# One expert step deeper, gate transpose first, and the second half of mixed outputs scaled by VectorE

**Trace summary.** How to read it: one execution, slowest core, us unless ns; L and a number is a source line. 1 busy time by engine, 2 the same in 40 slices (tenths; PEclk the granted TensorE clock), 3 DMA queues, 4 the chain that set the end, 5 groups by cost and what they waited for, 6 DMA issues and landing times.

```text
span 654.8 us, 16198 instructions
## 1 busy us (share of the span) xinstructions
PE 585.2 (89%) x4033; PEld 400.3 (61%) x4033; DVE 366.2 (56%) x1438; ACT 392.3 (60%) x1306; POOL 359.3 (55%) x409
## 2 busy tenths in 40 slices
PE   3799889898899887985899999999999989998996
PEld 1366556565666555632677778788778767443554
DVE  4589688888888777554423323333333323551686
ACT  2588678777777777331055556666556555773443
POOL 4124576766767666563035555555555555345992
PEclk9799799999999999696999999999999999997999
DMA  8994234444344433394436666666566555425998
GB/s 271 303 295 154 104 147 162 158 158 156 148 155 148 156 145 146 146 325 177 112 107 194 196 192 197 175 182 182 170 171 171 171 155 153 136 92 220 410 409 276
DMA packets 65288, 123.16 MB, mean 188 GB/s; under 512 B 10032, under 2 KB 44208, under 8 KB 65200
## 3 DMA queue, kind: packets, MB, share of 16 engines
q1 hardware_dynamic: 48032, 78.08, 38.3%
q0 software_dynamic: 13056, 39.86, 16.5%
q10 hardware_dynamic: 4112, 4.19, 2.0%
HBM read 58.49 MB, written 63.60 MB: 186 GB/s over the span
## 4 chain that ended last, share of the span: by engine, by line
PE 68%; issue 10%; ACT 8%; DVE 7%; another core or an unknown queue 2%; ACTq 2%; DMA 1%; POOL 1%; DVEq 0%; POOLq 0%; SPq 0%
PE pS L880 15%; PE pS L673 8%; PE pS L895 8%; PE pO L808 5%; PE pQV L787 4%; PE pS L713 4%; PE pQV L689 2%; PE pQV L866 2%; PE pO L770 2%; PE pT L753 2%; PE pT L779 2%; PE pO L689 2%; PE pT L866 2%; ACT w L541 2%
## 5 line engine op out<-in xcount | busy, mean ns | idle before, releaser
L458 POOL DMA_INDIRECT ys<-gsh,dst x144 | 138.3, 961 | 154.2 <-ACT gsh L606 113.1
L429 POOL DMA_INDIRECT xs<-xg,posi x128 | 124.4, 972 | 71.2 <-DVE posi L1001 37.0
L880 PE MATMUL pS<-w,after_a 128*128 x512 | 133.8, 384 | 2.0 <-ACT after_a L588 1.8
L880 PEld LDWEIGHTS pS<-w,after_a 128*128 128x128 f32 x512 | 87.2, 190 | 12.2 <-issue 4.8
L895 PE MATMUL pS<-w,after_a 128*128 x256 | 77.5, 385 | 0.0
L605 ACT CAST dst<-xg 128x1 int32 x128 | 24.5, 192 | 78.7 <-PE pS L895 46.0
L787 PE MATMUL pQV<-w 128*128 128x512 f32 x128 | 64.8, 631 | 0.5 <-ACT w L524 0.5
L673 PE MATMUL pS<-x2T_all,ws 128*128 128x512 f32 x112 | 55.9, 653 | 9.9 <-issue 7.6
L1202 DVE COPY after_a<-pO 128x128 f32<-128x128 f32 x72 | 21.0, 292 | 78.0 <-PE pO L885 64.3
L606 ACT ACTIVATE gsh<-pS,xg 128x256 f32<-128x256 f32 x128 | 60.8, 475 | 0.2 <-issue 0.2
L1202 DVE COPY after_a<-pT 128x128 f32<-128x128 f32 x72 | 21.0, 292 | 68.2 <-PE pT L885 54.4
(11 more groups left out here) (197 smaller groups left out, 1201.9 us busy)
## 6 DMA issues: line engine op xcount, KB each, us to landing
xg<-xs SPq DMA_DIRECT2D x128, 160.0 KB
ys<-gsh SPq DMA_DIRECT2D x32, 512.0 KB
w<-ys SPq DMA_DIRECT2D x32, 512.0 KB, 15.5
w<-in_L_ffn_W ACTq DMA_DIRECT2D x1, 4096.0 KB
out<-xall SPq DMA_DIRECT2D x32, 128.0 KB, 2.0
xall<-in_L_attn_X SPq DMA_DIRECT2D x1, 3072.0 KB, 13.9
xs<-padrow SPq DMA_DIRECT2D x32, 80.0 KB
xg<-xs SPq DMA_DIRECT2D x32, 80.0 KB
```

What stands on the lines that cost most here:

```text
L429: pool.indirect_dma_start(out=xs, out_offset=bass.IndirectOffsetOnAxis(ap=posi[:, a.r8, k:k + 1], axis=0), in_=xr[:, a.r8, :], in_offset=N ...
L458: pool.indirect_dma_start(out=ys, out_offset=bass.IndirectOffsetOnAxis(ap=dst[:, j % 8:j % 8 + 1], axis=0), in_=y[:, j % 8, :], in_offset= ...
L880: last = pe.matmul(pS[a.b][:, 0:2 * F], xgT[:, a.b, k, :], w13_of(e, k), start=(k == 0), stop=(k == KC - 1))
```

**Old kernel.**

| | before |
|---|---|
| time of 3 runs | 652.37 us (650.07 to 658.76) |
| profiled execution, its time | 656.49 us |
| profiled execution, span | 654.8 us |
| TensorE busy | 585.2 us (89%) |
| ScalarE busy | 392.3 us (60%) |
| VectorE busy | 366.2 us (56%) |
| GpSimd busy | 359.3 us (55%) |
| first up projection of the uniform tiles | 326.97 us from the start |
| end of the last scaling | 593.8 us from the start |

**Task.**

```python
x = x + attention(layernorm(x), Wq, Wv, q_norm_w, v_norm_w)
xf = layernorm(x).reshape(T, D)                  # T = 4096, D = 256
scores = softmax(xf @ Wg); weights, indices = top_k(scores, 4)
for e in range(32):
    xg = xf[tokens routed to e]
    out = (silu(xg @ W1[e]) * (xg @ W3[e])) @ W2[e]     # W1, W3: 256 x 128, W2: 128 x 256
    y[those tokens] += out * weight
x = x + y + shared_expert(xf)
```

**Patch.** The pipeline becomes one step deeper: the gate transpose moves from tile i-2 to tile i-3 and stands ahead of the up projection in TensorE's order, and the down projection and the output scaling move from tile i-3 to tile i-4. In mixed tiles ScalarE scales the first half alone, and VectorE scales the second half with a `tensor_scalar` and its own semaphore `y2_done`, on which the scatter, the loads and TensorE wait as well. The staging buffers of the second expert are laid out anew: 3 for the up weights and 6 for the down weights in place of 4 for both. VectorE reads an expert's number once for each tile in place of twice. A line that adds `y2_done` to the list of semaphores is cut here.

```diff
@@ -91,6 +91,9 @@
     def column(j, h=0):
         return P + 2 * (j - NU) + h if mixed(j) else j
 
+    def mixed_among(n):
+        return max(n - NU, 0)
+
     def load_count(j):
         return sum(32 if mixed(i) else 16 for i in range(j % 8, j + 1, 8))
 
@@ -210,15 +213,12 @@
         geT = after_a[:, 1024:1280].rearrange("p (b f) -> p b f", b=2)
         y = gsh[:].rearrange("p b f t -> p (b f t)").rearrange("p (b c) -> p b c", b=8)
 
-        def second(j):
-            n = (j - NU) % 4
-            return x2T_all[:, n % 2, n // 2 * 3 * D:(n // 2 + 1) * 3 * D]
-
-        def w13_second(j, k):
-            return second(j)[:, k * 2 * F:(k + 1) * 2 * F]
+        def w13_second(j):
+            return x2T_all[:, 0, (j - NU) % 3 * KC * 2 * F:((j - NU) % 3 + 1) * KC * 2 * F]
 
         def w2_second(j):
-            return second(j)[:, KC * 2 * F:KC * 2 * F + D]
+            return x2T_all[:, 1, (j - NU) % 6 * D:((j - NU) % 6 + 1) * D]
+
         dst = sb("dst", [P, 8], I32)
         parts_a = w13[:].rearrange("p e k n f -> p (e k n f)").rearrange("p (b k c) -> p b k c", b=16, k=TOP_K)
         parts_b = arena.rearrange("p (b k c) -> p b k c", b=8, k=TOP_K)
@@ -340,6 +340,7 @@
             block_at = [sp.alloc_register(f"block_at{n}") for n in range(4)]
             for j in range(NJ):
                 wait(sp, S["y_done"], j - 7)
+                wait(sp, S["y2_done"], mixed_among(j - 7))
                 if j == PADS_BY:
                     sp.wait_ge(S["padded"], 16 * E)
                 if mixed(j):
@@ -455,6 +456,7 @@
             pool.wait_ge(S["ys_zeroed"], 16 * ZC)
             for j in range(NJ):
                 pool.wait_ge(S["y_done"], j + 1)
+                wait(pool, S["y2_done"], mixed_among(j + 1))
                 pool.indirect_dma_start(out=ys, out_offset=bass.IndirectOffsetOnAxis(ap=dst[:, j % 8:j % 8 + 1], axis=0),
                                         in_=y[:, j % 8, :], in_offset=None).then_inc(y_out[j % 8], 16)
 
@@ -590,22 +592,21 @@
                     wait(act, S["hb_ps"], a.t + 1)
                     wait(act, S["ge_done"], a.t - 1)
                     act.activation(sge[:, a.b, :], pS[a.b][:, 0:F], ACT.Silu).then_inc(S["sge_done"], 1)
-                if (a := tile_of(3)) is not None:
+                if (a := tile_of(4)) is not None:
                     wait(act, S["y_ps"], a.t + 1)
                     wait(act, y_out[a.r8], 16 * (a.t // 8))
                     if mixed(a.t):
                         e = [expert_of(a, h) for h in range(2)]
                         for h in range(2):
                             act.copy(dst[h * HB:(h + 1) * HB, a.r8:a.r8 + 1], xg[h * HB:(h + 1) * HB, a.r8, bass.ds(e[h] + DST, 1)])
-                        act.activation(y[0:HB, a.r8, :], pS[2 + a.b][0:HB, 0:D], ACT.Copy, scale=xg[0:HB, a.r8, bass.ds(e[0] + D, 1)])
-                        act.activation(y[HB:P, a.r8, :], pS[2 + a.b][HB:P, 0:D], ACT.Copy, scale=xg[HB:P, a.r8, bass.ds(e[1] + D, 1)]
+                        act.activation(y[0:HB, a.r8, :], pS[2 + a.b][0:HB, 0:D], ACT.Copy, scale=xg[0:HB, a.r8, bass.ds(e[0] + D, 1)]
                                        ).then_inc(S["y_done"], 1)
                     else:
                         e = expert_of(a)
                         act.copy(dst[:, a.r8:a.r8 + 1], xg[:, a.r8, bass.ds(e + DST, 1)])
                         act.activation(y[:, a.r8, :], pS[2 + a.b][:, 0:D], ACT.Copy, scale=xg[:, a.r8, bass.ds(e + D, 1)]
                                        ).then_inc(S["y_done"], 1)
-            pipelined(NJ, 3, expert_step)
+            pipelined(NJ, 4, expert_step)
 
             def copy_parts(t):
                 wait(act, S["parts_sum"], t + 1)
@@ -846,10 +847,10 @@
             pe.wait_ge(S["gsh_done"], FC * NPRE)
             pe.wait_ge(S["z_done"], QT * NPRE)
 
-            number = [pe.alloc_register(f"expert{n}") for n in range(4)]
+            number = [pe.alloc_register(f"expert{n}") for n in range(8)]
 
             def expert_of(a):
-                return nc.s_assert_within(pe.snap(number[a.r4]), 0, E - 1, skip_runtime_bounds_check_because="the table holds experts 0 .. E-1 only")
+                return nc.s_assert_within(pe.snap(number[a.r8]), 0, E - 1, skip_runtime_bounds_check_because="the table holds experts 0 .. E-1 only")
 
             def w13_of(e, k):
                 return w13[:, bass.ds(e, 1), k, :, :].rearrange("p a n f -> p (a n f)")
@@ -859,12 +860,16 @@
 
             def expert_step(tile_of):
                 if (a := tile_of(0)) is not None:
-                    pe.reg_load(number[a.r4], erow[0:1, column(a.t):column(a.t) + 1])
+                    pe.reg_load(number[a.r8], erow[0:1, column(a.t):column(a.t) + 1])
                     pe.wait_ge(loaded[a.r8], load_count(a.t))
                     wait(pe, S["xT_done"], a.t - 1)
                     for g in range(KC):
                         last = pe.transpose((pT0, pQV)[a.b][:, g * P:(g + 1) * P], xg[:, a.r8, g * P:(g + 1) * P], ident[:])
                     last.then_inc(S["xT_ps"], 1)
+                if (a := tile_of(3)) is not None:
+                    wait(pe, S["ge_done"], a.t + 1)
+                    wait(pe, S["gT_done"], a.t - 1)
+                    pe.transpose((pT1, pO)[a.b][:, 0:P], ge[:, a.b, :], ident[:]).then_inc(S["gT_ps"], 1)
                 if (a := tile_of(1)) is not None:
                     e = expert_of(a)
                     wait(pe, S["xT_done"], a.t + 1)
@@ -873,20 +878,17 @@
                         pe.wait_ge(S["w13_staged"], a.t - NU + 1)
                         for k in range(KC):
                             pe.matmul(pS[a.b][0:HB, 0:2 * F], xgT[:, a.b, k, 0:HB], w13_of(e, k), start=(k == 0), stop=(k == KC - 1))
-                            last = pe.matmul(pS[a.b][HB:P, 0:2 * F], xgT[:, a.b, k, HB:P], w13_second(a.t, k),
+                            last = pe.matmul(pS[a.b][HB:P, 0:2 * F], xgT[:, a.b, k, HB:P], w13_second(a.t)[:, k * 2 * F:(k + 1) * 2 * F],
                                              start=(k == 0), stop=(k == KC - 1))
                     else:
                         for k in range(KC):
                             last = pe.matmul(pS[a.b][:, 0:2 * F], xgT[:, a.b, k, :], w13_of(e, k), start=(k == 0), stop=(k == KC - 1))
                     last.then_inc(S["hb_ps"], 1)
-                if (a := tile_of(2)) is not None:
-                    wait(pe, S["ge_done"], a.t + 1)
-                    wait(pe, S["gT_done"], a.t - 1)
-                    pe.transpose((pT1, pO)[a.b][:, 0:P], ge[:, a.b, :], ident[:]).then_inc(S["gT_ps"], 1)
-                if (a := tile_of(3)) is not None:
+                if (a := tile_of(4)) is not None:
                     e = expert_of(a)
                     wait(pe, S["gT_done"], a.t + 1)
                     wait(pe, S["y_done"], a.t - 1)
+                    wait(pe, S["y2_done"], mixed_among(a.t - 1))
                     if mixed(a.t):
                         pe.wait_ge(S["w2_staged"], a.t - NU + 1)
                         pe.matmul(pS[2 + a.b][0:HB, 0:D], geT[:, a.b, 0:HB], w2_of(e), start=True, stop=True)
@@ -894,9 +896,10 @@
                     else:
                         last = pe.matmul(pS[2 + a.b][:, 0:D], geT[:, a.b, :], w2_of(e), start=True, stop=True)
                     last.then_inc(S["y_ps"], 1)
-            pipelined(NJ, 3, expert_step)
+            pipelined(NJ, 4, expert_step)
 
             pe.wait_ge(S["y_done"], NJ)
+            pe.wait_ge(S["y2_done"], NM)
             pe.wait_ge(S["gT_done"], NJ)
             for g in range(NPRE, NG):
                 for m in range(FC):
@@ -1184,19 +1187,17 @@
             shared_add(2)
 
 
-            second_at = [dve.alloc_register(f"second{n}") for n in range(4)]
+            second_at = [dve.alloc_register(f"second{n}") for n in range(8)]
 
             def second_of(j):
-                r = second_at[(j - NU) % 4]
-                dve.reg_load(r, erow[0:1, column(j, 1):column(j, 1) + 1])
-                return nc.s_assert_within(dve.snap(r), 0, E - 1, skip_runtime_bounds_check_because="the table holds experts 0 .. E-1 only")
+                return nc.s_assert_within(dve.snap(second_at[j % 8]), 0, E - 1, skip_runtime_bounds_check_because="the table holds experts 0 .. E-1 only")
 
             dve.wait_ge(S["h_ps"], FC * NPRE)
             dve.wait_ge(S["w13_in"], 16 * 2 * KC)
             dve.wait_ge(S["w2_in"], 16)
 
             def expert_step(tile_of):
-                if (a := tile_of(2)) is not None:
+                if (a := tile_of(3)) is not None:
                     wait(dve, S["gT_ps"], a.t + 1)
                     wait(dve, S["y_ps"], a.t - 1)
                     dve.tensor_copy(geT[:, a.b, :], (pT1, pO)[a.b][:, 0:P]).then_inc(S["gT_done"], 1)
@@ -1204,15 +1205,21 @@
                     wait(dve, S["sge_done"], a.t + 1)
                     wait(dve, S["gT_ps"], a.t - 1)
```

(16 more changed lines are left out.)

**Estimate beforehand.** TensorE was taken to bound uniform tiles and ScalarE mixed ones; 3.4 (mixed steps) + 1 (drain) + up to 1.5 (order and depth), less about 1 (extra step), gave 5 us off 652.4: 647.5 us, range 642 to 654.

**After the run.** The kernel now needs 0.89% more time.

The changed kernel is slower. In 26 runs of each on the same chips it took 662.39 us (median, 656.11 to 668.76) against 655.7 us (650.07 to 665.27): a ratio of 1.0089, 95% interval 1.0064 to 1.0115, about 5.8 us. The profiled execution took 662.06 us.

The account below looks back on a forecast made before the run.

Parts of the forecast that it names:

- TensorE sets the pace in the uniform tiles: 128 uniform tiles: up projections follow each other every 1.63 us, with TensorE busy 78.20 of 80 us.
- the order brings at most 1.5 us there: Uniform tiles: new order and deeper pipeline win at most 1.5 us of removable waits of 2.8 + 1.8 + 0.6 us.
- The sum: Whole kernel: 3.4 + 1 + up to 1.5, less about 1, is 5 us of 652.4.
- A buffer comes free one step later: Token loads: each loses 1.63 us of lead; one uniform step in ten waiting 0.8 us costs 10 us, time about 658.
- ScalarE bounds the mixed steps: Mixed tiles: the chain runs through ScalarE from the first halved outputs on, 2.3 us a step.
- moving one scaling frees them to the 1.93 us of TensorE: Mixed tiles: 0.47 us less on ScalarE in each of 16 tiles leaves about 1.83 us, below TensorE's 1.93.
- 2.0 to 2.05 us: Mixed tiles: forecast step time, limited by VectorE and TensorE together.
- not 0.42: Mixed tiles: the second scaling was to take VectorE 0.42 us, by its 256-wide PSUM add.
- 3.4 us for the steps: Mixed tiles: some 12 steps win about 0.28 us each, 3.4 us.
- about 1 us for the drain: Drain: four scalings at 1.4 us each become about 1.0 us, winning 1 us more.
- up to 1 for the extra step: Drain: latency of the extra pipeline step, about 1 us taken off the gain.

**Why the prediction was wrong.**

**The outcome and its main cause.** The kernel became 0.9% slower (662.39 against 655.7 us), because the token loads lost lead. A tile's buffer is freed by its scaling; the pipeline put the scaling one step later and kept 8 buffers, and the time from that scaling to the first use of the next tile in the buffer fell from 5.32 to 3.90 us (medians). TensorE's weight loads for the transposes then waited 16 times for loads in the uniform tiles, 10.2 us together, where they had waited once, and those 128 tiles took 232.4 us in place of 225.7. This was shown from both sides. With a ninth buffer in the changed kernel the waits are gone and the time is 0.9928 of the kernel before. With the loads of the kernel before held one tile longer, and nothing else changed, 12 such waits appear, its uniform tiles take 227.2 us beside 220.3 on the same chip, and the time is 1.0196 of it.

**"TensorE sets the pace in the uniform tiles, and the order brings at most 1.5 us there": right as far as it went.** With nine buffers the uniform tiles took 219.6 us, 0.7 us less than the 220.3 us with the old order and depth on the same chip. The new order is harmless there. The sum then treated the rest of the stage as unchanged, and it was not.

**"A buffer comes free one step later": named, and left out of the sum. This is the step that failed.** I had it as the strongest way to a slower kernel, priced it at 10 us for one step in ten waiting 0.8 us, and gave the likeliest case nothing of it, without a reason. Some 16 of 128 tiles waited, 0.64 us each by the weight loads' idle time. So the frequency and the size were nearly right and the likelihood was wrong. What the prediction did not do is to set the lead against the loads. Of 5.32 us of lead, SyncE's turn (the wait for its queue, the address, the issue) leaves about 4.5 us for the load; of 3.90 us it leaves about 3.2, and 3.0 up to the weight loads that go ahead of the transposes. The loads take about 2.4 us, but one in ten takes over 3.1 us, and the longest took 4.9. In the kernel before, 16 of the 117 loads that could be timed took over 3.0 us, and TensorE waited for one; in the kernel after, 14 of 118 did, and it waited 16 times. The one wait for a load in the kernel before, 1.2 us of TensorE's matmuls, was of this kind: SyncE issued the load 1.7 us after its buffer came free, and it took 4.89 us (407.87 to 412.8 us).

The Trainium skill, page "DMA: Bandwidth & Descriptors", section "Anatomy of one DMA — SWDGE (gpsimd) path", gives a DMA that GpSimd issues some 2.0 us fixed plus bytes over 436 GB/s. For 160 KB that is an estimate of 2.4 us for a load that is alone. The loads here are issued by SyncE, so it is a yardstick only. The median of about 2.4 us agrees with it; the loads on the chains of the two traces took 3.0 to 4.9 us with the scatters running beside them, and these decide whether the lead is enough.

**"ScalarE bounds the mixed steps, and moving one scaling frees them to the 1.93 us of TensorE": the first half held, the second did not, and the size was too large.** With the scaling alone moved, the mixed stage took 39.3 us in place of 41.2 (traces of two chips) and the kernel 0.9956 of the time before, with an interval of 0.9918 to 0.9994; so the part of the change that was counted as the gain is one. But its steps went from 2.3 only to 2.22 us, and TensorE alone bounded them there. The 1.93 us came from the first mixed up projections, between which the down projection is still that of a uniform tile, as the timeline of the kernel before shows (L875 mixed up with 64 columns, L885 gate transpose, L895 uniform down with 128):

```profile
555.27 0.38 PE L875 MATMUL pS<-w,after_a 128*64 x1
...
555.58 0.33 PE L885 MATMUL pT<-ident,after_a 128*128 128x128 f32 x1
...
555.75 0.60 PE L895 MATMUL pS<-w,after_a 128*128 x2
```

With mixed down projections TensorE needs 2.22 us in the old order. The 1.93 us of the undisturbed steps in the changed kernel come from the gate transpose standing beside the token transposes: put back behind the up projection in the changed kernel, the steps took 2.22 us again. The sum had nothing for this in the mixed tiles, so that the step came out near its 2.0 to 2.05 us is luck. VectorE's scaling took 0.49 us, not 0.42, and did not bound the undisturbed step.

I had 3.4 us for the steps and about 1 us for the drain, less up to 1 for the extra step. Measured were 1.9 us in the changed kernel: 1.6 in the steps and 0.3 in the drain. Steps of 2.7 to 3.6 us stand between the short ones. Part of them is again a late load, since a mixed tile needs two loads. SyncE's 32 issues for the 16 mixed tiles follow each other by 1.1 us on average, 2.2 us for each tile, which is more than an undisturbed step. The other long steps have ScalarE's or VectorE's queue ahead of TensorE in the chain; they stand in the kernel with nine buffers too, where no load was late. What holds those up was not tried.

That 0.49 us is for 64 x 256 elements read from PSUM. VectorE copies weights of the same width from SBUF to SBUF in 0.29 us. The Trainium skill, page "VectorE: DVE Perf Modes", section "Why PSUM operands drop a tier", says that an fp32 operand in PSUM holds VectorE at its basic rate. The two times are in line with it, though the two operations differ in more than the memory.

**The sum.** Forecast were about 5 us less; measured were 1.9 us won in the mixed tiles, 6.7 us lost in the uniform ones, and 0.3 and 0.5 us in the stages around them, 5.5 us more in the two profiled executions.

**What to carry to other kernels.**

A pipeline that is made deeper lengthens the life of every buffer that its last stage still reads. Before that, take the time from the event that frees a buffer to its next use, and set it against the slow loads rather than against the typical one or the number of waits. Here a lead of 5.3 us held and one of 3.9 us did not, with loads of 2.4 us in the median and up to 4.9. If a step of lead is lost, give a buffer for it: one more turned 0.9% slower into 0.7% faster, each against the kernel before on its own chip. And a load that shows one short wait in a trace tells that the slowest load has used up the lead.

And take an engine's own time for a step from a step that holds the same work: TensorE's 1.93 us was read where one of its four parts was still of the other kind.

**What was not expected of the hardware.**

In mixed tiles the place of the gate transpose sets TensorE's own step. With the order token transposes, up, gate transpose, down, it takes 2.22 us, both in the kernel before with one scaling moved to VectorE and in the deeper pipeline once the transpose was put back behind the up projection. With all transposes together it takes 1.93 us. The pieces of the chain show where: the first 64-column matmul after a transpose of the full width stands in it with 0.36 us and the following ones with 0.21; the gate transpose stands with 0.26 us behind 64-column matmuls and with 0.11 behind the other transposes (the kernel after, 584 to 587 us):

```profile
584.11 0.37 PE pT L867 x2
584.48 0.11 PE pO L872
584.59 0.36 PE pS L880
...
585.17 0.21 PE pS L880
...
585.60 0.21 PE pS L894
```

(L867 token transposes, L872 gate transpose, L880 up, L894 down.) So each pass from one width to the other and back costs about 0.3 us (0.15 + 0.15), and the new order has one where the old one had two. The Trainium skill, page "TensorEngine Tiling (Array Packing)", section "Key Properties", says that changing the tiling mode drains TensorE; the traces agree in that each change costs time, about 0.15 us here.
